# Loading all experts' first weights ahead of the choice, spreading batch 1's transposes, splitting low-rank factors compactly, and own final buffers for each chunk

## What was changed

The three experts' first weights (3 MB) are loaded into `w1_all` right behind the first tokens and the factors, in four quarters of 128 rows each; the choice then only selects the slice that is split. ScalarE takes the absolute values from raw tokens with a bias and a scale instead of normalised ones. Of batch 0, six tiles are transposed ahead of the first expert tile and two behind it, and seven of eight router products move into pass n = 0. Batch 1's transposes move from pass n = 0 to pass n = 1, one behind each of tiles 0 to 6 (the first in pass 0). The low-rank factors are split as 128 x 1376 values, stored to DRAM as fp16 halves and loaded to their rows. In the last group every chunk has its own gate and token buffers, carved from tiles that are free by then, and its gates and bases are made earlier; the loop over chunks is unrolled.

```diff
+        w1_all = reg_c[:, 0:E * KT * D].rearrange("p (e n) -> p e n", e=E)
+        FA, FB = (R * NA + 4 * R * D) // P, (R * NBR + 4 * R * D) // P
+        factor = reg_e[:, 1024:1024 + FA + FB]
...
+        fin_gates = [fin_g, codes[:, :, :].bitcast(F32), term[:, 0:SPC, :], stack32[:, 0:SPC, :]]
+        fin_tokens = [[(fin_x, 0, 4)], [(stack32, 4, 2), (scl, 0, 2)], [(scl, 2, 1), (suma, 0, 3)], [(act32, 0, 3), (term, SPC, 1)]]
...
-        BIAS_AT = [{1: (), 2: (0, 1, 2, 3), 3: ()}, {1: (3,), 2: (), 3: ()}]
-        GATE_AT = [{1: (), 2: (0, 1, 2, 3), 3: ()}, {1: (0, 1, 2, 3), 2: (), 3: ()}]
-        BASE_AT = [{1: (), 2: (), 3: (0, 1, 2, 3)}, {1: (), 2: (0, 1, 2, 3), 3: ()}]
+        BIAS_AT = {(2, 3, 1): 0, (2, 3, 2): 1, (2, 3, 3): 2, (3, 0, 1): 3}
+        GATE_AT = {(2, 3, 2): 0, (2, 3, 3): 1, (2, 3, 4): 2, (3, 0, 2): 3}
+        BASE_AT = {(2, 3, 4): 0, (3, 0, 2): 1, (3, 1, 1): 2, (3, 1, 2): 3}
...
-            def load_first_w1(j):
+            def load_all_w1():
                 for k in range(KT):
-                    sp.dma_start(wstage[:, 0, k * D:(k + 1) * D],
-                                 w1[bass.ds(j, 1), k * P:(k + 1) * P, :].rearrange("a p f -> p (a f)")).then_inc(first_w_in[k], 16)
+                    sp.dma_start(w1_all[:, :, k * D:(k + 1) * D],
+                                 w1[:, k * P:(k + 1) * P, :].rearrange("e p f -> p e f")).then_inc(first_w_in[k], 16)
...
+            load_x(3)
+            load_x(4)
+            sp.dma_start(factor[:, 0:FA], factors_a).then_inc(factors_in, 16)
+            sp.dma_start(factor[:, FA:FA + FB], factors_b).then_inc(factors_in, 16)
+            load_all_w1()
             load_x(5)
+            load_x(6)
+            j = expert(0)
+            load_b1(j, 0)
             sp.wait_ge(setup_done, 2)
             for p in range(4):
                 load_codes(p)
             sp.dma_start(ascl[:, :, :], attn_scales).then_inc(attn_in, 16)
-            j = expert(0)
-            load_first_w1(j)
-            load_b1(j, 0)
+            sp.wait_ge(xt_ps, HALF)
             load_w(j, 0, 1)
...
+            for h in range(2):
+                gp.dma_start(a_store[h, :, :], factor16[:, h, 0:FA]).then_inc(factors_stored, 16)
+                gp.dma_start(b_store[h, :, :], factor16[:, h, FA:FA + FB]).then_inc(factors_stored, 16)
...
+            def absolute_raw(t):
+                act.wait_ge(shift_ready, t // 2 + 1)
+                if t >= NTERM:
+                    act.wait_ge(abs_done, t - NTERM + 1)
+                nc.scalar.activation(term[:, t % NTERM, :], token_tile(t), ACT.Abs, bias=shift[:, t:t + 1], scale=rstd[:, t:t + 1],
+                                     accum_out=absum[:, t:t + 1]).then_inc(abs_done, 1)
...
+            act.wait_ge(idx_ready, 1)
+            j = act.value_load(idx[0:1, 0:1], min_val=0, max_val=E - 1)
             for k in range(KT):
                 act.wait_ge(first_w_in[k], 16)
-                nc.scalar.activation(wpair[:, 0, 0, k, :], wstage[:, 0, k * D:(k + 1) * D], ACT.Copy, scale=WS).then_inc(first_w_hi, 1)
-            exps(0)
+                nc.scalar.activation(wpair[:, 0, 0, k, :], w1_all[:, bass.ds(j, 1), k * D:(k + 1) * D].rearrange("p a f -> p (a f)"),
+                                     ACT.Copy, scale=WS).then_inc(first_w_hi, 1)
...
-            token_low(2)
-            token_low(3)
             first_logits(0)
+            normalise(4)
+            normalise(5)
             abs_sums(0)
+            normalise(6)
             choose(0)
-            for t in range(4, HALF):
+            for t in range(1, 4):
                 token_low(t)
-            logits(0)
+            normalise(7)
+            vec.wait_ge(idx_ready, 1)
+            j = vec.value_load(idx[0:1, 0:1], min_val=0, max_val=E - 1)
             for k in range(KT):
-                first_w_low(k)
-            coefficients(0)
+                first_w_low(j, k)
...
-                    if n == 1 and t == 0:
-                        transpose(NST - 1)
-                    if n == 1 and t == 4:
-                        pe.wait_ge(xt_lo, NST)
+                    if n == 0 and t in (0, 1):
+                        transpose(6 + t)
+                    if n == 0 and t == 2:
+                        pe.wait_ge(idx_ready, 2)
+                        for u in range(1, HALF):
+                            router(u)
+                    if n == 1 and t == 1:
                         strengths(1)
-                        for u in range(HALF, NST):
-                            router(u)
+                        router(HALF)
+                    if n == 1 and t < 7:
+                        transpose(HALF + 1 + t)
...
-                    if n == 0 and s:
-                        transpose(HALF + s - 1)
+                    if n == 0 and s == 3:
+                        transpose(HALF)
...
-                    if new is None:
-                        add_b2(c, batch, BIAS_AT[last][v], last)
-                        if isinstance(c, int) and not last:
-                            add_b2(c + 1, batch, (v - 1,), True)
-                        for s in BASE_AT[last][v]:
-                            base(c, s, last)
+                    if isinstance(c, int):
+                        if (g, c, v) in BIAS_AT:
+                            add_b2(BIAS_AT[g, c, v])
+                        if (g, c, v) in BASE_AT:
+                            base(BASE_AT[g, c, v])
```

More of the change, by code:

```diff
@@ L165, in build, with tokens_of @@
         ascl = sb("ascl", [P, KT, 3 * NB], F32)
+        stack32 = stack[:, 0:6 * 2 * D].bitcast(F32).rearrange("p (n d) -> p n d", d=D)
+        fin_gates = [fin_g, codes[:, :, :].bitcast(F32), term[:, 0:SPC, :], stack32[:, 0:SPC, :]]
+        fin_tokens = [[(fin_x, 0, 4)], [(stack32, 4, 2), (scl, 0, 2)], [(scl, 2, 1), (suma, 0, 3)], [(act32, 0, 3), (term, SPC, 1)]]
+        def tokens_of(c, s):
+            for tile, first, n in fin_tokens[c]:
+                if s < n:
+                    return tile[:, first + s, :]
+                s -= n
         ident = sb("ident", [P, P], F32)
@@ L211, in build @@
         attn_in = sem("attn_in")
[L212 to L215, removed]
+        factors_in = sem("factors_in")
+        factors_hi = sem("factors_hi")
+        factors_lo = sem("factors_lo")
+        factors_stored = sem("factors_stored")
+        stack_in = sem("stack_in")
         setup_done = sem("setup_done")
@@ L244, in build @@
         b2_in = sem("b2_in")
-        b2_half = [sem(f"b2_half{last}") for last in range(2)]
-        b2_added = [sem(f"b2_added{last}") for last in range(2)]
+        b2_half = sem("b2_half")
+        b2_added = sem("b2_added")
         lora_in = sem("lora_in")
-        lora_hi = sem("lora_hi")
-        lora_ready = sem("lora_ready")
+        lora_zero = sem("lora_zero")
+        stack_zero = sem("stack_zero")
         pre_ps = sem("pre_ps")
@@ L290, in build @@
         down_read = sem("down_read")
[L292 to L295, removed]
+        fm_in = [sem(f"fm_in{c}") for c in range(NCH)]
+        fx_in = [sem(f"fx_in{c}") for c in range(NCH)]
         fgate = sem("fgate")
@@ L430, in _ @@
             sp.dma_start(ident[:, :], eye).then_inc(eye_in, 16)
-            for q in (2, 3, 4):
-                load_x(q)
+            load_x(2)
             for dst, src in ((gw[:, :, :], gate_w), (share[:, :, :], region), (gtail[:, 0, :], gate_tail.to_broadcast([P, E])),
@@ L490, in _, with load_final @@
             sp.wait_ge(mix_stored, 16 * B)
[L492 to L501, removed]
+            def load_final(c):
+                sp.dma_start(fin_gates[c], m_store.rearrange("b s p d -> p (b s) d")[:, SPC * c:SPC * (c + 1), :]).then_inc(fm_in[c], 16)
+                s = 0
+                for tile, first, n in fin_tokens[c]:
+                    sp.dma_start(tile[:, first:first + n, :], x_chunks[c, :, s:s + n, :]).then_inc(fx_in[c], 16)
+                    s += n
             sp.wait_ge(x1_ps, 16)
@@ L506, in _ @@
                 sp.dma_start(b2rows[:, n, :], b2[bass.ds(j, 1), :].to_broadcast([P, D])).then_inc(b2_in, 16)
[L507 to L513, removed]
-                for s in range(SPC):
[L515 to L522, removed]
+            load_final(0)
+            sp.wait_ge(uready, 3 * UNITS)
+            for c in range(1, NCH):
+                load_final(c)
+            for c in range(NCH):
+                for s in range(SPC):
+                    sp.wait_ge(fout, SPC * c + s + 1)
+                    sp.dma_start(out.rearrange("(c p s) d -> c p s d", c=NCH, p=P)[c, :, s, :], tokens_of(c, s)).then_inc(stored[s], 16)
             for s in range(SPC):
@@ L530, in _, with rows_of @@
             gp.sem_inc(mix_free, 1)
[L531 to L536, removed]
+            nc.gpsimd.memset(lora[:, 0:5, :], 0.0).then_inc(lora_zero, 1)
+            nc.gpsimd.memset(stack[:, :], 0.0).then_inc(stack_zero, 1)
+            gp.wait_ge(factors_hi, 2)
+            gp.wait_ge(factors_lo, 2)
+            for h in range(2):
```

(188 more changed lines are left out.)

227 lines of the change are left out of this document (83 added, 144 removed), and 10 rows, old and new, of the table SLOT_STEPS.

## The computation

```python
xn = _layernorm(x)
# branch s, every weight is NF4[codes] * scales (blocks of 64) plus a low-rank B @ A
attn = (q(xn) + k(xn) + v(xn)) / 3.0
x1 = xn + o(attn)
s = x1 + down(silu(gate(x1)) * up(x1))            # gate, up: 512 -> 1792
# branch g
ratio = mean(abs(xn[:, 307:])) / (mean(abs(xn[:, :307])) + 1e-8)     # per batch
scores = softmax(concat([xn, ratio]) @ gate_w + gate_b)              # 3 experts
top_val, top_idx = top_k(scores, 2)
for i in range(2):
    j = top_idx[:, 0, i]      # the experts of a batch are chosen by its first token
    moe_out += top_val[..., i] * (act[j](xn @ w1[j] + b1[j]) @ w2[j] + b2[j])
out = x + s * silu(moe_out)
```

## Where the time went without the edit

| | |
|---|---|
| time, median of 3 (lowest to highest) | 750.25 us (748.92 to 750.82) |
| the profiled execution: its time, its span | 748.92 us, 747.2 us |
| TensorE (PE) busy | 698.5 us, 93% of the span |
| VectorE (DVE) busy | 551.3 us, 74% |
| ScalarE (ACT) busy | 404.1 us, 54% |
| DMA moved | 60.68 MB, mean 81 GB/s |
| the chain that ended last | PE 79%, DVE 11%, issue 4%, ACT 4%, DMA 1% |

### Its profile

One profiled execution on the slowest core, in us unless ns is written; L12 is line 12 of the kernel. 1 busy time (PEld: TensorE's weight loads), 2 busy tenths in 40 slices (PEclk: granted clock), 3 DMA queues, 4 the chain that ended last, 5 costly groups with the idle time before them and its releaser, 6 DMA issues.

```text
span 747.2 us, 10950 instructions
## 1 busy us (share of the span) xinstructions
PE 698.5 (93%) x3478; PEld 327.5 (44%) x3478; DVE 551.3 (74%) x953; ACT 404.1 (54%) x657; POOL 9.5 (1%) x10
## 2 busy tenths in 40 slices
PE   3697789999999999999999999999999999999884
PEld 2343344444444445445544444444444444434332
DVE  6786578998998984787776668677776762286897
ACT  5486869688956756567657445354544531122121
POOL 0000210000000000000000000000000000000000
PEclk9999999999999999999999999999999999999998
DMA  6640064531215211312221111121111500305511
GB/s 232 223 131 14 16 86 155 195 103 29 78 59 173 83 60 29 84 37 67 65 66 48 56 56 28 56 57 57 34 50 56 197 1 0 113 0 169 168 45 69
DMA packets 31206, 60.68 MB, mean 81 GB/s; under 512 B 4880, under 2 KB 5008, under 8 KB 30736
## 3 DMA queue, kind: packets, MB, share of 16 engines
q1 hardware_dynamic: 30016, 54.69, 23.2%
q0 software_dynamic: 1152, 5.52, 3.0%
HBM read 51.81 MB, written 8.39 MB: 81 GB/s over the span
## 4 chain that ended last, share of the span: by engine, by line
PE 79%; DVE 11%; issue 4%; ACT 4%; DMA 1%; DVEq 0%; SPq 0%; ACTq 0%
PE ps L1223 25%; PE ps L1225 24%; PE ps L1224 24%; PE ps L1362 2%; DVE reg_a L1147 1%; DVE suma L902 1%; DVE reg_e L1138 1%; PE ps L1405 1%; DVE reg_e L1194 1%; PE ps L1278 1%; DMA reg_b<-in_w 1%; ACT term L565 1%; DVE bst L784 1%; DVE reg_e L1133 1%; DVE reg_d L1117 1%
## 5 line engine op out<-in xcount | busy, mean ns | idle before, releaser
L565 ACT ACTIVATE term<-codes,tbias 128x512 f32<-128x512 int32 x290 | 190.2, 715 | 5.3 <-DVE suma L902 5.1
L1223 PE MATMUL ps<-reg_b,reg_c 128*128 (+1 forms) x448 | 169.8, 379 | 0.0
L1224 PE MATMUL ps<-reg_b,reg_c 128*128 (+1 forms) x448 | 169.8, 379 | 0.0
L1225 PE MATMUL ps<-reg_b,reg_c 128*128 (+1 forms) x448 | 169.8, 379 | 0.0
L902 DVE SCALAR_TENSOR_TENSOR suma<-term,suma 128x512 f32<-128x512 f32 x174 | 119.4, 686 | 15.8 <-ACT term L565 11.6
L1117 DVE SCALAR_TENSOR_TENSOR reg_d<-ps,reg_d 128x512 f32<-128x512 f32 x56 | 38.6, 690 | 102.3 <-PE ps L1225 93.0
L719 ACT ACTIVATE reg_d<-reg_d 128x512 f16<-128x512 f32 x56 | 35.4, 631 | 118.1 <-DVE reg_d L1117 118.1
L1223 PE MATMUL ps<-reg_c,reg_d 128*128 128x512 f16 x224 | 85.0, 379 | 7.3 <-DVE reg_e L1194 7.3
L1225 PE MATMUL ps<-reg_c,reg_d 128*128 128x512 f16 x224 | 84.9, 379 | 0.0
L1224 PE MATMUL ps<-reg_c,reg_d 128*128 128x512 f16 x224 | 84.9, 379 | 0.0
L715 ACT ACTIVATE reg_d<-ps 128x512 f32<-128x512 f32 x56 | 33.2, 593 | 65.5 <-PE ps L1225 65.5
(11 more groups left out here) (162 smaller groups left out, 891.6 us busy)
## 6 DMA issues: line engine op xcount, KB each, us to landing
codes<-in_unit_codes SPq DMA_DIRECT2D x42, 256.0 KB, 2.7
scl<-in_unit_scales SPq DMA_DIRECT2D x84, 128.0 KB, 3.0
reg_b<-in_w SPq DMA_DIRECT2D x7, 1024.0 KB, 6.7
codes<-in_attn_codes SPq DMA_DIRECT2D x16, 256.0 KB, 3.1
m_store<-reg_c POOLq DMA_DIRECT2D x2, 2048.0 KB, 9.0
reg_c<-in_x SPq DMA_DIRECT2D x3, 1024.0 KB, 8.0
reg_e<-m_store SPq DMA_DIRECT2D x12, 256.0 KB, 5.1
reg_e<-in_x SPq DMA_DIRECT2D x12, 256.0 KB, 5.4
```

Source lines behind the costliest of these rows:

```text
L565: nc.scalar.activation(term[:, e, :], codes_k, ACT.Relu, bias=tbias[:, ws, e:e + 1], scale=NF4_TERMS[e][0] * (WS if ws else 1.0)).then_inc ...
L1223: mm(dst, stationary(0), moving(0), start=first, stop=False)
L1224: mm(dst, stationary(0), moving(1), start=False, stop=False)
L1225: return mm(dst, stationary(1), moving(0), start=False, stop=last)
```

## On the chip

Run time went down by 1.3%.

The changed kernel takes 740.40 us (median of 4, 737.82 to 741.88) against 749.59 us for the kernel before in the same rounds: a ratio of 0.9874 (95% interval 0.9837 to 0.9911). That is 9.2 us less, where 21 were forecast. The profiled execution took 739.23 us with a span of 737.6 us.

The account below looks back on a forecast made before the run. TensorE, busy 698.5 of 747.2 us, was taken to bound the kernel, leaving mostly its idle time to win: head 5 + batch 1's transposes 8 + tail 8 = 21 us of 750, so 729 us, from 717 to 742.

Parts of the forecast that it names:

- the 13 us forecast for the head and the expert passes: First expert multiply's start and batch 1's transposes between 60 and 120 us: claimed gains of 5 and 8 us.
- The head: First expert multiply starts near 24 us instead of 32.57, choice about 2 us sooner; of 8.5 us some 5 remain.
- The spread transposes: Batch 1's transposes, spread over two passes, fit between expert tiles; 8 of TensorE's 11 us idle (60 to 120 us) won.
- The sum: Whole kernel: 5 (head) + 8 (batch 1's transposes) + 8 (tail) = 21 us of 750, so 729 us.
- The tail: From 650 us on, gates and bases made earlier leave VectorE only hidden tiles and evictions: 3.5 and 4.5 us won.
- The strongest other way: Early loads delay the last weight quarter past 32 us, transposes stall in-order queues: near 755 us; slower given 0.04.

## Review

### Why the prediction was wrong

**The main cause.** All of the measured gain, 9.2 us of 749.59, comes from the last group's own buffers, and the 13 us forecast for the head and the expert passes did not come. Put alone into the kernel before, they bring it to 736.77 us, 12.1 us less, which is more than the whole change does (740.40). The other parts together cost about 3 us at the start of x1 (239.0 instead of 236.1 us): the last tile of the four expert passes starts at 221.1 instead of 216.7 us, and 1.7 us of that come back between it and x1. The largest single piece of the loss is a load: with the first weights of pass 2 issued ahead of a piece of codes instead of behind it, and nothing else changed, that tile starts at 216.7 us again and the kernel takes 735.34 us. Even then the head and the passes give only 1.4 us at the start of x1 (234.7 instead of 236.1 us).

**The head, forecast at 5 us, gave nothing.** The first expert product was to start near 24 us instead of 32.57. This step failed twice. First, it took the row at 32.57 us of the chain of waits for the first expert product. The timeline shows that product at 28.75 us; 32.57 was its last quarter. A start at 24 us was thus worth under 5 us, and the transposes and routers moved behind it were to be paid from that. It started at 27.86 us, 0.9 us sooner. Second, the choice was forecast 2 us sooner and came 2 us later: the index was written at 24.73 us instead of 22.75. Two scalings of the identity, 0.2 us each in the kernel before, ended only after 2.9 us, at 9.06 us, when GpSimd's fill of 128 x 6912 zeros ended (3.12 + 5.86 = 8.98 us). Started later, the fills leave the scalings at 0.2 us and the first product at 25.4 us. The SBUF — State Buffer page of the Trainium skill, section SBUF: two separate sides, calls the port pair that GpSimd shares with VectorE's instructions in a two-port mode an exclusive lock, held for a whole instruction; the trace agrees, in that the scalings ended 0.1 us behind the fill. The fill is 2.4 us of the 4 that were missed: without it the index came at 22.30 us, 0.45 us sooner than in the kernel before. In that trace VectorE stood 0.52, 1.33 and 0.89 us for ScalarE's absolute values of the raw tokens, for which it did not wait in the kernel before; that this is the rest was not tested. And even the earlier start left no measurable gain at the end (739.04 against 740.40 us, with executions from 736.3 to 740.8): pass 0 has other limits.

**The moved work cost more than its own length.** Tiles are counted from 0, each of 12 matmuls. The seven routers behind tile 2 waited 1.5 us for token halves that VectorE makes in order, and the next eight matmuls went out 0.38 to 0.43 us apart instead of 0.22: the granted clock from 42 to 44 us was 0.50, the low one. Then the second weights of pass 0: their staging lies where the first tokens lay, so they load only when batch 0's eighth tile of tokens is transposed, and their split was put behind tile 5. TensorE waited 4.66 us for it, and the next tile took 4.8 us instead of 2.6, as the granted clock from 60 to 64 us was 0.50, which is 1.2 instead of 2.4 GHz. Together pass 0's second product started 8.0 us later than before and its second tile 10.2 us later.

**The spread transposes gave what was forecast, and it was spent in advance.** Forecast at 8 us of 11, they took TensorE's idle time from 60 to 120 us from 11.2 to 3.2 us. In tile starts they won 10.3 us between the second tile of pass 0's second product and the end of the pass, about 2.6 of them (an estimate: six tiles of four matmuls, 0.11 us each) being transposes that pass 1 now does. That made good the 10.2 us lost ahead of them; 2.0 us more were won up to tile 26, and lost again right behind it. What of this the compact factor splits gave was not measured apart.

**Where waits stand behind one another, removing one is not worth its length.** The sum took its gains as adding up. With the split of pass 0's second weights two tiles sooner, that product started 5.1 us sooner, but the kernel took 741.33 us: TensorE then waited 4.1 us for the low-rank factors, which the change sends through DRAM and back, and the pass ended 0.9 us sooner. With late fills, early split and early load together the kernel took 735.44 us, the same as with the early load alone.

**A later consumer's load was delayed by a piece of codes.** SyncE issues in order. The first weights of pass 2 stand behind a piece of codes whose buffer comes free only when the third attention piece is merged. In the kernel before that merge ended at 94.0 us and the load waited for batch 1's choice, written at 112.7 us. The change writes this choice at 103.2 us, but deals the merge to a later slot, where it ends at 117.9 us, so the load went out at 119.0 instead of 113.5 us, ScalarE stood 6.25 us in front of it, and the low-rank product on TensorE waited 2.4 us more, again with a tile at the low clock behind it. The prediction had no term for this. The load issued at 110.0 us gives 4.4 us back, in full, to the end. Right behind tile 26 another 1.4 us go to seven routers that now stand there.

**The tail, forecast at 8 us, was 11 to 12.** The mechanism was right and the size too small: of the 13.07 us that TensorE idled in the last 27 us the forecast left 8.6, and 5.6 were left. With its gates and bases done, VectorE starts to read the last sums while TensorE still makes them: the span now ends 5.6 us behind the end of TensorE's last matmul (731.9 to 737.6 us), where it was 9.6 us (737.6 to 747.2). The nine waits of TensorE for readers of the last group's banks, 7.3 us, are gone. VectorE's first reads of the last sums, in the kernel before and in the changed one:

```profile
739.76 1.28 DVE L1194 SCALAR_TENSOR_TENSOR reg_c<-ps,reg_c 128x512 f32<-128x512 f32 x2
```

```profile
730.02 1.34 DVE L1215 SCALAR_TENSOR_TENSOR stack<-ps,stack 128x512 f32<-128x512 f32 x2 [1.10 <-PE ps L1243]
```

**The strongest other way came in part.** By it the early transfers would delay the last quarter of the weights past 32 us, and stalled in-order queues would bring the time near 755 us. 3 MB of weights and 0.7 MB of factors ahead of the codes delayed nothing that TensorE waited for: ScalarE's first split waited for the choice, not for a transfer. The estimate of the DMA limit, 340 GB/s, was low: from 10 to 20 us the engines moved 396 GB/s at a share of 1.04. Stalled in-order queues did come: with the moved work they cost 17.3 us of tile starts (11.3 up to tile 9, 6.0 between tiles 26 and 30) against the 12.3 us won between the two, so the passes ended late, and the tail made it good.

```profile
10.00:20.00 10.00, 3.59 (x21) 2.73 (x22) 7.56 (x27) 5.76 (x15) 0.00 (x0) 1.00 1.04 396
...
25.84 2.19 ACT L625 ACTIVATE reg_b<-reg_c 128x512 f16 x4 [2.40 <-DVE idx L873]
```

In the first of these rows, a stretch of the changed kernel, the last two numbers are the DMA share and GB/s; in the second, a row of ScalarE's timeline, the bracket gives the idle time and what ended it.

What stays open: how much of pass 0 could be won with the factors split sooner or kept off DRAM was not tried. The 3 us that head and passes cost are known only roughly, from the starts of tiles in single traces: behind the same 1.5 us wait of the routers one tile took 4.3 us in the changed kernel and 2.6 us in the one with the earlier split, as only the first had matmuls at the low clock.

### What to carry to other kernels

A row of the chain of waits says which link the end hangs on, not when a stage began: before a stage is given a start, read that engine's timeline and find its first instruction. When work moves behind a start, price the place it lands in as well: what its inputs wait for there, which in-order queue it lengthens, and the tile at the low clock that can follow a wait. A change of several parts is worth splitting; here one part was better than the whole, and the loss of the others hung largely on one load's place in a queue.

### What the runs showed of the hardware

- A fill by GpSimd held VectorE's two short scalings until it ended: they took 2.90 and 2.86 us instead of 0.19 and 0.22, while VectorE's statistics of two tiles ran at 0.69 us beside the same fill, no longer than before.
- A wait of TensorE can cost more than itself. After 4.66 us idle ten matmuls went out 0.43 us apart, and the tile took 4.8 us instead of 2.6; the granted clock of that stretch was 0.50. It is not so behind every wait: in the kernel before, the matmuls of 512 columns behind a wait of 3.08 us (at 67.31 us) went out 0.22 us apart, and with the last group's part alone six of those behind the same wait were 0.43 us apart. The TensorE: Matmul & The Clock Gate page of the Trainium skill, section Wait — 56ns, not 53.3ns?, gives 426.7 and 215.7 ns between matmuls of 512 columns at the two clocks; the trace agrees (0.43 and 0.22 us).

```profile
60.00:62.00 2.00, 1.54 (x4) 0.50 0.59 156
62.00:64.00 2.00, 2.00 (x6) 0.50 0.84 296
64.00:66.00 2.00, 2.00 (x9) 0.77 0.99 315
66.00:68.00 2.00, 2.00 (x11) 1.00 0.14 36
```

These rows are two-microsecond stretches of TensorE alone in the changed kernel: busy time with the count of matmuls, clock, DMA share, GB/s. Four to six matmuls are counted in a stretch at the low clock, eleven at the full one.
